# How far two of four batches run behind the other two through a feed forward and a quantising

**Profile.** The page is one execution under the profiler, slowest core; times in us unless marked ns, Lnnn a source line. Parts: engine busy times, 40 slices in busy tenths (PEclk is TensorE's granted clock), DMA queues, the critical chain, the costliest instruction groups (busy, mean ns, idle before and its releaser), DMA issues.

```text
span 530.3 us, 10602 instructions; the slowest of 8 cores (527.1 to 530.3 us)
## 1 busy us (share of the span) xinstructions
PE 478.7 (90%) x4078; PEld 342.0 (64%) x4078; DVE 345.7 (65%) x655; ACT 230.8 (44%) x638; POOL 272.7 (51%) x268
## 2 busy tenths in 40 slices
PE   3989899897999999887898889998999989999995
PEld 3956568785777676655565546776667766665574
DVE  1486857477557777856677877748867488677142
ACT  1723443123445565313653544446534465364411
POOL 9055511114393420111886886637866368777701
PEclk9999999999999999979998989999999999999998
DMA  7950000002112222370000000000000000000000
GB/s 208 290 156 1 2 1 1 0 4 68 36 37 70 70 71 55 93 232 1 2 1 11 5 2 1 1 6 19 0 1 1 6 19 1 2 2 0 2 1 17
DMA packets 13756, 19.86 MB, mean 37 GB/s; under 512 B 2523, under 2 KB 9976, under 8 KB 13578
## 3 DMA queue, kind: packets, MB, share of 16 engines
q1 hardware_dynamic: 13706, 19.18, 12.8%
HBM read 18.20 MB, written 0.41 MB: 35 GB/s over the span
## 4 chain that ended last, share of the span: by engine, by line
PE 63%; DVE 11%; ACT 10%; POOL 8%; issue 5%; DMA 1%; SPq 0%; POOLq 0%; ACTq 0%; DVEq 0%
PE psum L635 60%; POOL scores L1642 6%; ACT prob_ring L1025 3%; ACT probsT L1025 2%; PE psum L733 2%; ACT parts L1025 2%; DVE pmax L1491 1%; DMA a_bo<-in_L_attn_bo 1%; DVE xf_tok L1251 1%; PE psum L675 1%; DVE stat L1243 1%; ACT out_w L1025 1%; ACT q_hl L1025 1%; PE psum L847 1%; PE psum L823 0%
## 5 line engine op out<-in xcount | busy, mean ns | idle before, releaser
L1025 ACT ACTIVATE prob_ring<-psum 120x400 f32<-120x400 f32 (+2 forms) x224 | 100.7, 466 | 158.3 <-PE psum L635 156.6
L1642 POOL TENSOR_TENSOR scores<-scores,prob_ring 120x800 f32<-120x800 f32 x63 | 119.4, 1895 | 28.6 <-ACT prob_ring L1025 23.2
L1491 DVE TENSOR_REDUCE pmax<-psum 100x2 f32<-100x960 f32 (+1 forms) x96 | 108.0, 1157 | 25.6 <-PE psum L635 25.5
L635 PE MATMUL psum<-prob_ring,ctx_tok 120*64 120x200 f32 (+1 forms) x768 | 77.9, 346 | 0.0
L635 PE MATMUL psum<-q_hl,hid 128*120 128x400 f16 (+1 forms) x192 | 68.0, 354 | 7.0 <-ACT q_hm L1025 2.9
L635 PEld LDWEIGHTS psum<-prob_ring,ctx_tok 120*64 120x64 f32 (+1 forms) x768 | 52.0, 140 | 22.2 <-issue 8.0
L635 PE MATMUL psum<-hid,q_hl 128*100 128x480 f16 (+1 forms) x192 | 56.3, 375 | 10.0 <-DVE pmax L1491 4.8
L635 PEld LDWEIGHTS psum<-q_hl,hid 128*120 128x120 f16 (+1 forms) x192 | 25.3, 132 | 40.4 <-ACT prob_ring L1025 20.3
L635 PE MATMUL psum<-q_hm,kblock 65*121 65x400 f16 (+1 forms) x144 | 48.1, 334 | 0.0
L1642 POOL TENSOR_TENSOR scores<-prob_ring 121x800 f32<-121x800 f32 x16 | 31.1, 1942 | 30.3 <-ACT prob_ring L1025 30.0
L1565 POOL TENSOR_TENSOR kblock<-expq,rows_sb 128x400 f16<-128x400 f16 x32 | 26.5, 853 | 32.7 <-PE psum L635 24.4
(11 more groups left out here) (190 smaller groups left out, 884.6 us busy)
## 6 DMA issues: line engine op xcount, KB each, us to landing
prob_ring<-in_head_w SPq DMA_DIRECT2D x16, 288.0 KB, 3.1
f_W<-in_L_ffn_W SPq DMA_DIRECT2D x2, 1024.0 KB, 11.7
prob_ring<-in_head_w SPq DMA_DIRECT2D x16, 96.0 KB, 3.2
ctx_tok<-in_ctx SPq DMA_DIRECT2D x4, 360.0 KB
a_weights<-in_a_weights SPq DMA_DIRECT2D x1, 1024.0 KB
prob_ring<-in_head_w SPq DMA_DIRECT2D x16, 64.0 KB, 3.3
f_W<-in_L_ffn_w_gate SPq DMA_DIRECT2D x1, 1024.0 KB, 7.9
a_weights<-in_L_ffn_w_up SPq DMA_DIRECT2D x1, 1024.0 KB, 10.7
```

Source lines behind the costliest of these rows:

```text
L635: return nc.tensor.matmul(out, lhsT, rhs, start=start, stop=stop)
L1025: return nc.scalar.activation(out, in_, func, **kw)
L1491: V.tensor_reduce(pmax[:, 2 * heads:2 * heads + 2, piece:piece + 1], w[0:T, :, 0:chunk_at((piece + 1) * CPIECE) - chunk_at(piece * CPIECE) ...
L1642: G.tensor_tensor(psums[0:K, :, :], old[0:K, :, :], prob[g % 4][0:K, :, :], ALU.add)\
```

**Timings so far.**

| what | before |
|---|---|
| time, median of three runs | 530.1 us |
| the profiled execution: span of its slowest core | 530.3 us (cores: 527.1 to 530.3) |
| TensorE matmul busy | 478.7 us (90%) |
| VectorE busy | 345.7 us (65%) |
| GpSimd busy | 272.7 us (51%) |
| ScalarE busy | 230.8 us (44%) |
| TensorE on the chain that ended last | 63% |
| VectorE, ScalarE, GpSimd on it | 11%, 10%, 8% |

**Reference program.**

```python
def _L0_ffn_ref(x, W1, W2):
    h = jnp.einsum('bsd,fd->bsf', x, W1)          # 256 -> 1024
    q = jnp.clip(jnp.round(h / 0.1), -32768, 32767)
    return jnp.einsum('bsf,df->bsd', jax.nn.gelu(q * 0.1), W2)
...
def bit_linear(x, w):
    ws = 1.0 / jnp.clip(jnp.mean(jnp.abs(w)), 1e-05, None)
    wq = jnp.clip(jnp.round(w * ws), -1.0, 1.0) / ws
    xs = 127.0 / jnp.clip(jnp.max(jnp.abs(x), axis=-1, keepdims=True), 1e-05, None)
    xq = jnp.clip(jnp.round(x * xs), -128.0, 127.0) / xs
    return jnp.einsum('bsh,oh->bso', xq, wq)
...
x_norm = x * jax.lax.rsqrt(jnp.mean(x * x, axis=-1, keepdims=True) + EPS) * w_norm
qkv = bit_linear(x_norm, w_qkv)
```

**Change tried.** The lag of slots 2 and 3 is one group everywhere, where it was three groups between the first feed forward (`hid_a`) and the second layer's quantising (`quant_xT`). The setting of one row of ones on VectorE moves from behind slot 3's `hid_a` to behind its `out_f0`.

```diff
 LAG = 1
-LONG_LAG = 3
+LONG_LAG = 1
 GROW = "hid_a"
 SHRINK = "quant_xT"
...
-                if (stage, j) == ("hid_a", SLOTS - 1):
+                if (stage, j) == ("out_f0", SLOTS - 1):
                     ones_row(0)
```

**After the run.** Change in run time: +0.54%.

The changed kernel takes 534.4 us (median of 9 runs, 533.4 to 535.9); the ratio to the kernel before, over runs of both on the same chip, is 1.0054 with a 95% interval of 1.0034 to 1.0073. It is slower. Now and then an execution falls into a state that is some per cent slower (one of the nine of the kernel before took 552.9 us), and no ratio or mean in this document counts those.

What follows compares the result with a forecast made beforehand. TensorE's fixed order was taken to bound up to slots 2 and 3's down product, then VectorE's quantising and rotation chain; rope's end moves from 127.42 to near 130 us, so 530.1 + 2.7 = 532.8 us, range 530.2 to 535.8.

Steps and rivals of the forecast that it cites:

- Slower by 2.7 us, with 532.8 us the likeliest: Whole kernel: nearly all of 2.7 us reaches the end, 532.8 us; slower by over 0.2% had chance 0.75.
- The down product of slots 2 and 3 ends 1.5 us earlier: TensorE, feed forward: fillers and head thirds leave the stretch before this product, which ends some 1.5 us earlier, near 115 us.
- The new waits of TensorE in the feed forward: TensorE before the down product: two more waits, for hidden copies and GELU, of about a microsecond each.
- The first quantising waits for the third normalising of slots 2 and 3, with the memset ahead of it, and ends near 121.5 us: VectorE: that normalising, behind the memset, ends near 118 us, and the quantising behind it near 121.5 us.
- The second quantising ends at 126 to 127 us, since its squares stand behind a head third: VectorE and ScalarE: at once it would end at 125 us; squares behind a head third make it 126 to 127.
- Scaling, rotation and rope in series, rope ending near 130 us instead of 127.42: Slots 0 and 1, VectorE and GpSimd: these follow the second quantising instead of being hidden; rope ends near 130 us.
- Nearly all of it reaches the end: Stages behind rope of slots 0 and 1: their order is kept, so nearly all of 2.7 us reaches the end.
- The memset: VectorE: setting the row of ones stands ahead of the third normalising of slots 2 and 3; no size of its own.
- The other side, 528.5 us,: Second quantising follows at once, rotation is short, earlier down product carries through: near 528.5 us; faster by over 0.2%, chance 0.12.

**Why the prediction came out, and where it did not.**

**Main cause.** The change takes away an overlap. Before, slots 0 and 1 made their root mean square and their quantising (the first) while slots 2 and 3 ran the feed forward, and their scaling and rotation under the quantising of slots 2 and 3 (the second). Now all of this stands in series behind the down product of slots 2 and 3: on a core at full clock the way from the end of that product to the end of rope of slots 0 and 1 grows from 10.79 to 15.28 us (+4.49), and the product itself ends only 2.31 us earlier. About 2 us stay at the start of the second attention (53.25 to 53.42 us before, 55.23 to 55.25 us after, from the first matmul of the feed forward). Cutting the rotation of slots 0 and 1 from 40 heads to one gave 1.05 us of the stretch back, which shows that the rotation is in series now; before, it was done at 124.19 us, ahead of the end of the second quantising at 125.56.

A smaller part is lost in the feed forward itself, where TensorE waits anew for copies, for GELU and in smaller gaps. With the up product of slots 2 and 3 put back behind the down product of slots 0 and 1, and all else as changed, the down product of slots 2 and 3 ended another 0.84 us earlier and the stretch took 54.40 us; so seen, the series costs 1.15 us and the feed forward 0.84. With the feed forward as changed, all behind it in the order of before and the memset of the row of ones out of the way, the stretch took 54.62 us; so seen, the feed forward costs 1.37. The two don't add (1.15 and 1.37 against 2.0), so how the 2 us divide depends on which part is put back.

**Slower by 2.7 us, with 532.8 us the likeliest.** The direction held, and the measured ratio of 1.0054 is 2.9 us on 530.1. That the two sizes lie so close is in part luck. On a full-clock core the order costs 1.9 to 2.0 us in the stretch, not 2.7, and that size too lies in the measured interval (1.8 to 3.9 us). The sum had no term for the granted clock, on which the slowest profiled core lost about 1 us in the stretch. Yet clock was lost before the change as well. Over the 9 runs of the changed kernel and 56 runs of the kernel before, timed in three groups beside the experiments, the mean granted clock of all cores was 0.992 after and 0.991 before, and their mean span 530.0 and 528.1 us (527.9 to 528.3 by group). So the average core is 1.9 us longer at no lower a clock, about what the order costs in the stretch; the clock tells which cores come last (0.987 on three of them in the profiled execution, 0.996 on the four shortest). How much of the slowest core's 2.9 us is clock stays open: eight more filler pairs on TensorE around the wait for the first quantising gave a ratio of 1.0037 with an interval (1.0017 to 1.0057) that covers 1.0054.

**The down product of slots 2 and 3 ends 1.5 us earlier.** Mis-sized: 2.31 us. The displaced fillers and head third come to about 3.4 us from start to start in the trace of before; with the feed forward put back the product ended 3.15 us earlier. The new waits of TensorE in the feed forward were put at two of about a microsecond, and cost 0.84 us in all: 0.26 for the copies of slots 2 and 3, GELU's first wait 1.00 instead of 0.66, and smaller gaps.

**The first quantising waits for the third normalising of slots 2 and 3, with the memset ahead of it, and ends near 121.5 us.** It ended at 121.57 us, but this step named the wrong engine, and the number came out by luck, because the two paths end close together: VectorE was free only 0.44 us earlier. What the second half of the quantising waited for last was GpSimd, whose root mean squares of slots 0 and 1 had their squares from ScalarE at 109.70 us and still ran only at 116.16 us, behind the norm of slot 3 in GpSimd's own order; ahead of that norm it stood idle for 2.63 us. Taking the memset of the row of ones out of the gap left the stretch at 55.33 us. The Trainium skill ("PSUM — Partial Sum Buffer", section "Engine vs sequencer instructions") calls the queues of ScalarE, VectorE and GpSimd strict FIFO; by that rule the trace agrees, with 6.5 us of standing behind.

**The second quantising ends at 126 to 127 us, since its squares stand behind a head third.** This wait did not come: it ended at 125.13 us. The squares do stand behind a head third's copies on ScalarE, but they were done at 119.77 us, before VectorE had finished the first quantising, and the two ran back to back but for 0.28 us.

**Scaling, rotation and rope in series, rope ending near 130 us instead of 127.42.** Right in kind: 129.44 us. From the end of the second quantising to the end of rope it took 4.31 us instead of 1.86; the prediction had 3 to 4. So the end of rope lies near the forecast because the earlier second quantising and the longer series cancel. (From 127.42 to 130 it is 2.6 us; the sum uses 2.7.)

**Nearly all of it reaches the end.** At the first transposition of the second attention the 2 us are still there, and the mean span of all cores shows them. But on the four cores that kept the full clock through the stretch the step fails, since a loss of clock that the kernel before has further on does not occur there: the way from the first output product of the second attention to the first maximum of the large cross attention took 11.5 us on them, and before 13.1 to 13.5 us on five of eight cores. Their spans (527.6 to 527.7 us) are no longer than the shorter ones of before (527.1 to 527.9).

**The memset** was told as a part of the delay. Moved alone, in the order of before, it makes the kernel slower by 0.43% (0.20 to 0.65) and the second quantising 1.04 us later, the rest with a lower clock on all eight cores; in the changed order, taking it out of the way gave nothing back (55.33 us). So it is no part of the measured outcome.

**The other side, 528.5 us,** rested on the earlier down product carrying through. It was real, 2.31 us, and was used up behind it.

**What to carry to other kernels.**

When two groups of work run staggered, look for the long chain of small operations on the side engines and give it the other group's matmuls to hide under; a shorter stagger looks tidier, but here it put the two chains end to end on VectorE and GpSimd. Where several waits lie close together, undoing one part shows only the next: the memset cost 0.43% in one order and nothing in the other, so parts of a change must be tried in the order in which they will stand. And with eight cores the slowest decides, so read the effect from a stretch on every core before the whole time, and compare the mean over the cores with the slowest. A sum whose total comes out can still have its steps wrong in opposite directions, so each step is to be compared with its own row.

**What was not expected of the hardware.**

The same wait of TensorE ended in two ways. In the kernel after all cores stand 2.21 or 2.22 us before the first quantising's transposition; behind it five cores keep the full granted clock and three (1, 3 and 7) don't. Core 0 keeps it there and loses it behind the next wait, of 2.30 us (0.50 from 133 to 136 us). Busy time, granted clock and DMA by stretches, TensorE, kernel after, first of core 4, then of core 7 (columns: stretch, its length, busy time, matmuls, granted clock, DMA share, GB/s):

```profile
120.00:123.00 3.00, 1.57 (x16) 1.00 0.36 110
123.00:128.00 5.00, 5.00 (x45) 1.00 0.00 0
```

```profile
120.00:123.00 3.00, 0.78 (x8) 0.89 0.54 156
123.00:128.00 5.00, 5.00 (x25) 0.50 0.00 0
```

Core 7 does 25 matmuls in the five microseconds in which core 4 does 45, at 0.50, the lower of the two levels (1.2 GHz). Its stretch took 57.17 us against 55.25. Both cores had done the same work in the same order up to there, core 7 about 1.2 us later. The three that lost the clock came out of the wait last (at 122.60 to 123.16 us, the others at 121.43 to 121.97), but in the kernel with the rotation cut to one head a core that came out at 122.13 lost it and one at 122.50 kept it. So being late is not the whole of it, and what decides is not shown. In the kernel before the wait for the second quantising, 2.18 to 2.31 us, cost one core of eight its full clock; with the memset of the row of ones put ahead of it there it took 3.22 to 3.33 us, and all eight lost it.
